# A 16-batch token tower on one core: new step order and PSUM banks, a shorter scattered record, an accumulating scatter of the FFN results, and a one-hot selection for the last batch

## Chip, cores and metric

The kernel runs on one core of one Trainium2 chip. The metric is the device time of the whole program in microseconds; the median of three runs of the kernel before is 886.13 us (885.12 to 887.68).

## What is computed

16 batches of 512 tokens go through an embedding, a gated attention block and a mixture-of-depths FFN. Cut to what matters here:

```python
h = token_embedding(x) * 16                       # 4 tables, each with its projection
a = layernorm(h); a = ln1(a)
qk = silu(a @ Wqk.T); v = silu(a @ Wv.T); gate = silu(a @ Wg.T)
quad_q, lin_q, quad_k, lin_k = rope(qk * gamma + beta)       # 4 heads
attn = relu(quad_q @ quad_k.T / 64 + bias) ** 2              # within groups of 64 tokens
out = gate * (attn @ v + lin_q @ (lin_k.T @ v) / n)
h = h + ln2(out @ Wo.T + bo)
y = layernorm(h)                                  # base of the output
scores = y @ w_router; top = the 256 highest of the batch's 512 tokens
out = h + y;  out[top] += sigmoid(scores[top]) * (gelu(y[top] @ W1) @ W2)
```

So each output row is a base row, `h + y`, and for the 256 selected tokens of a batch a weighted FFN row is added.

## The kernel before

One batch is one step. Each engine has its own instruction list, written out by hand in a function `step(b)` (a loop for steps 2 to 14, and steps 0, 1 and 15 apart), and the engines are coupled by semaphores only. Every large product is made of three products of high and low halves: ScalarE rounds a tile to its high half, VectorE subtracts it to get the low half, TensorE multiplies. Step b holds the attention of batch b, the embedding and first normalisation of batch b+1 (`rows_T`, `embed_mm`, `z_T`), and the selection and FFN of batch b-1 (`selected_T`, `ff1`, `ff2`; the last pieces of `ff2` fall into the next step).

TensorE's names, in the order of a step: `qk`, `vs`, `gates`, `quad`, `score_row`, `kvs`, then `outs(0)` to `outs(3)` (L1201, L1204) with the embedding between them, `selected_T` (L1137), `ff1`, `project` (starts at L1210), and back to `qk`. VectorE takes each `outs(e)` product with the gate (L871) and later subtracts the rounded copy (L873); ScalarE rounds it in between (`gated_hi`, L599).

How a selected token travels: ScalarE makes `y` (`make_y`, L516) and the base row (`make_base`, L525, four instructions, `base` semaphore) of batch b-1. VectorE ranks the tokens. GpSimd scatters the record of each token (y, base, weight, token number: 514 floats) to DRAM by rank (L420). SyncE (SP) then does two things in order for each batch: it stores the base rows to the output (`store_base`, L349), which waits for `base`, and it loads the 256 best records back (`load_selected`, L356), which waits for the scatter. Only then can TensorE transpose them in `selected_T`, ScalarE take `ys_hi` (L570, `take_ys`), VectorE `ys_lo` (L819), and `ff1` start. At the end VectorE computes `final = ffn * weight + base` (L838), and GpSimd writes these rows over the stored ones (L431).

ScalarE's list holds `make_base(b-1)` between `take_gate(b, 1)` and `take_lk(b)`, in the first half of the step. SP's list is four lines:

```python
with sp.Fori(1, BATCHES) as b:
    store_base(b)
    load_selected(b)
```

Of the kernel before, what the change touches and what calls it, by code (L numbers as in the profile page):

```python
# [43 lines left out]
WEIGHT, TOKEN = 2 * D, 2 * D + 1  # L44
REC = 2 * D + 2
# [3 lines left out]
LATE = [("cos", SEQ), ("sin", SEQ)]  # L49
# [4 lines left out]
def build(nc, a, out):  # L54
    ctx = ExitStack()
    with ctx:
# [31 lines left out]
        ident, ln1_w0, head_gain, head_bias, ln1_w, ln1_b, b_qk, b_g, b_1, cos, sin = (  # L88
# [32 lines left out]
        x2 = gate[:, 2:4, :].rearrange("p a (b d) -> p (a b) d", d=D)  # L121
# [15 lines left out]
        base = rec[:, :, D:2 * D]  # L137
        sel = sb("sel", [P, SLOT_TILES, REC])
# [3 lines left out]
        score = sb("score", [P, TILES])  # L142
        ties = sb("ties", [P, 2 * SEQ - P], mybir.dt.bfloat16)
# [10 lines left out]
        final = sb("final", [P, SLOT_TILES, D])  # L154
# [13 lines left out]
        for name, per in dict(  # L168
# [11 lines left out]
            ff1_ps=4, act=8, hid_hi=4, hid_lo=4, ff2_ps=4, final=2, ids=1,  # L180
# [9 lines left out]
        s_const = sem("s_const")  # L190
        s_pos = sem("s_pos")
# [99 lines left out]
        raw_o = sel[:, :, :].rearrange("p k n -> p (k n)")[:, 0:HC * D].rearrange("p (c n) -> p c n", c=HC)  # L291

        rec_flat = rec[:, :, :].rearrange("p t n -> p (t n)")
        rec_half = [rec_flat[:, REC * 2 * i:REC * 2 * i + F] for i in range(2)]
# [12 lines left out]
        FIRST_ROWS, FIRST_H = (0, 5, 6, 7), (1, 2)  # L307
        WARMING = 16
# [59 lines left out]
        def _(pool):  # L368
# [56 lines left out]
            def put_final(b):  # L425
# [3 lines left out]
                pool.tensor_tensor(pool_probe[:, :], one[0:1, :], neg_half[0:1, :], ALU.mult)  # L429
# [38 lines left out]
            root(2, BATCHES - 1)  # L468
            put_final(BATCHES - 2)
            scatter(BATCHES - 1)  # L470
# [4 lines left out]
        def _(sc):  # L475
# [7 lines left out]
            def rows_hi(b, t, bank=0):  # L483
# [70 lines left out]
            def take_v(b, ts):  # L554
                for t in ts:
                    after(sc, "v_ps", b, t)
                    after(sc, "out_ps", b - 1)
                    done(sc.activation(v[:, t, :], ps[:, 2 + t % 2, :], ACT.Silu), "v")  # L558

            def take_gate(b, e):  # L560
# [3 lines left out]
                else:  # L564
                    after(sc, "base", b - 1)
# [41 lines left out]
            def take_kv(b):  # L607
# [3 lines left out]
                done(sc.activation(kv[1][QK:P, :], ps[0:QK, 3, :], ACT.Copy), "kv_hi")  # L611
# [24 lines left out]
            def step(b, first=False, second=False, last=False):  # L636
# [15 lines left out]
                v_hi(b, (2, 3))  # L652
                lq_hi(b)
                take_gate(b, 0)
                take_gate(b, 1)
                if not first:
                    router_tanh(b - 1)
                    make_base(b - 1)
                take_lk(b)
                take_gate(b, 2)  # L660
                take_gate(b, 3)
                if more:
                    rows_hi(b + 1, 0)
                take_kv(b)
                if not first:
                    switch_table(ACT.Gelu_apprx_tanh)
                if more:
                    rows_hi(b + 1, 1)
                gated_hi(b, 0)
                if more:  # L670
                    rows_hi(b + 1, 2)
                    take_h(b + 1, 0)
                gated_hi(b, 1)
                if more:
                    rows_hi(b + 1, 3)
                gated_hi(b, 2)
                if more:
# [3 lines left out]
                gated_hi(b, 3)  # L681
                if last:
                    take_ys(b - 1)
                    for g in range(FC // 2):
# [7 lines left out]
                if not first:  # L692
                    gelu(b - 1, 0)
                    hid_hi(b - 1, 0)
                make_z(b + 1, 0)
                if not first:
                    gelu(b - 1, 1)
                    hid_hi(b - 1, 1)
                zT_hi(b + 1, 0)
                make_z(b + 1, 1)  # L700
                if not first:
                    gelu(b - 1, 2)
                    hid_hi(b - 1, 2)
                    gelu(b - 1, 3)
                zT_hi(b + 1, 1)
# [10 lines left out]
            make_y(BATCHES - 1, 1)  # L716
            router_tanh(BATCHES - 1)
# [8 lines left out]
        def _(ve):  # L726
# [57 lines left out]
            def rows_lo(b, t, bank=0):  # L784
# [48 lines left out]
            def result(b):  # L833
# [30 lines left out]
            def split_kv(b):  # L864
                after(ve, "kv_hi", b)
                done(ve.tensor_tensor(kv[1][0:QK, :], ps[0:QK, 3, :], f32(kv[0][0:QK, :]), ALU.subtract), "kv_lo")

            def take_out(b, e):
                after(ve, "out_ps", b, e)
                after(ve, "gate", b, e)  # L870
                done(ve.tensor_tensor(gate[:, e, :], ps[:, 2 if e % 2 == 0 else 4, :], gate[:, e, :], ALU.mult), "prod")  # L871
                after(ve, "gated_hi", b, e)
# [8 lines left out]
            def tail2(b, p, between=None):  # L881
                after(ve, "rstd1", b)
                after(ve, "h_plus", b)
                for t in (2 * p, 2 * p + 1):
                    done(ve.scalar_tensor_tensor(x2[:, t, :], ps[:, 3 + p, half(t)], mv[1][:, t, 0:1], ln2w_all,  # L885
                                                 ALU.subtract, ALU.mult), "t2")
                for t in (2 * p, 2 * p + 1):
# [3 lines left out]
                if between:  # L891
                    between()
                after(ve, "h2", b, 2 * p + 1)
                normal_stats(2, b, p, lambda t: x2[:, t, :])
                if p == 1:
                    root_arg(2, b, 1.0, EPS)
# [66 lines left out]
            def step(b, first=False, second=False, last=False):  # L963
# [6 lines left out]
                split_v(b, (0, 1))  # L970
                if not first:
                    scores(b - 1, 0)
                    scores(b - 1, 1)
                rope(b, 1)
# [3 lines left out]
                if not first and not second:  # L978
                    result(b - 2)
                split_v(b, (2, 3))  # L980
                split_lq(b)
                take_quad(b)
                if not first:
                    count_higher(b - 1, (0, 1))
                take_lk(b)
                if not first:
                    count_higher(b - 1, (2, 3))
                    make_slot(b - 1)
                    make_weight(b - 1)
# [3 lines left out]
                split_kv(b)  # L993
                if more:
                    rows_lo(b + 1, 1)
                take_out(b, 0)
                if more:
                    rows_lo(b + 1, 2)
                take_out(b, 1)
                if more:  # L1000
                    rows_lo(b + 1, 3)
                    h_stats(b + 1, 0)
                take_out(b, 2)
                if more:
                    if not first:
                        take_ys(b - 1)
                    h_stats(b + 1, 1)
                take_out(b, 3)
# [3 lines left out]
                if last:  # L1012
                    wo_stats(b, 0)
                    take_ys(b - 1)
                    wo_stats(b, 1)
                    tail2(b, 0)
                    split_hidden(b - 1, 0)
                    tail2(b, 1)
                    for g in (1, 2, 3):
                        split_hidden(b - 1, g)  # L1020
# [3 lines left out]
                wo_stats(b, 0)  # L1024
                if not first:
                    split_hidden(b - 1, 1)
                zT_lo(b + 1, 0)
# [4 lines left out]
                tail2(b, 0)  # L1032
                if not first:
                    split_hidden(b - 1, 3)
                tail2(b, 1)
# [8 lines left out]
            result(BATCHES - 2)  # L1044
            count_higher(BATCHES - 1, range(TILES))
# [375 lines left out]
```

## Time and profile before

| | before |
|---|---|
| median of 3 runs | 886.13 us (885.12 to 887.68) |
| profiled execution | 886.27 us, span 884.5 us |
| mean granted clock of TensorE, share of full speed | 0.974 |
| busy share of PE, DVE, ACT, POOL | 90%, 69%, 66%, 34% |
| time from one `qk` to the next in steps 2 to 14 | 50.2 us |

The span is the time between the first and the last instruction; the profiled execution's own time is 1.8 us above it. A busy TensorE is not TensorE at its peak, because matmuls are pipelined: one of 256 columns takes 0.28 us in a row of the trace, while such rows start 0.12 us apart.

### The profile page before, as it was taken

To read this page: it belongs to the slowest core of one execution; us is meant where nothing else is said; L and a number is where in the kernel's file an instruction comes from. 1 tells how busy PE (TensorE), PEld (TensorE's weight loads), DVE (VectorE), ACT (ScalarE), POOL (GpSimd) and SP (SyncE) were. 2 spreads that over 40 slices of the span, in tenths; PEclk is the share of its full clock that TensorE was granted. 3 is DMA by queue.
4 is the path that set the end of the run, shared out by engine and by line. 5 is a ranking of instruction groups with operands and counts; after the bars stand their busy time and mean duration, and the time that the engine had idled before them with its cause. 6 is when DMAs were issued, how large, how long until landed. Compare 5 with 4: busy or idle time off the path is not lost.

```text
span 884.5 us, 16306 instructions
## 1 busy us (share of the span) xinstructions
PE 798.8 (90%) x5249; PEld 698.4 (79%) x5249; DVE 609.7 (69%) x1558; ACT 583.4 (66%) x1079; POOL 301.2 (34%) x335
## 2 busy tenths in 40 slices
PE   8677899999999999999999999998999999998725
PEld 6466697887979797888879798887979788886725
DVE  4777768586776859687676858676675958766531
ACT  3845768585766859585776859576685858576222
POOL 3213225244343415234342415234341424434030
PEclk9899899999999999999999999999999999999968
DMA  6211202212131212213120211213121221312030
GB/s 187 101 49 32 75 25 66 72 38 101 32 107 22 81 36 66 72 32 107 32 94 25 71 55 43 95 32 107 28 79 31 67 71 32 107 32 104 4 107 13
DMA packets 25582, 55.94 MB, mean 63 GB/s; under 512 B 3862, under 2 KB 12630, under 8 KB 25561
## 3 DMA queue, kind: packets, MB, share of 16 engines
q0 software_dynamic: 9920, 32.88, 12.3%
q1 hardware_dynamic: 15640, 22.80, 8.1%
q8 instruction: 11, 0.18, 0.1%
q14 instruction: 11, 0.08, 0.0%
HBM read 26.21 MB, written 29.46 MB: 63 GB/s over the span
## 4 chain that ended last, share of the span: by engine, by line
PE 31%; DVE 24%; ACT 22%; issue 15%; POOL 4%; DMA 2%; ACTq 0%; POOLq 0%; DVEq 0%; SPq 0%
PE ps L273 7%; PE ps L275 7%; PE ps L274 7%; DVE stats L771 5%; ACT rec L525 3%; DVE gate L885 3%; ACT gate L566 3%; DVE gate L889 3%; ACT scaled L550 3%; DVE v_or_gated_lo L873 2%; ACT v_or_gated_hi L599 2%; POOL rstd L398 2%; DVE gate L871 2%; ACT lq_hi_hi L605 2%; PE ps L1079 2%
## 5 line engine op out<-in xcount | busy, mean ns | idle before, releaser
L398 POOL TENSOR_TENSOR rstd<-arg,neg_half 128x4 f32<-128x4 f32 x48 | 56.4, 1176 | 297.4 <-DVE arg L782 297.4
L599 ACT ACTIVATE v_or_gated_hi<-gate 128x512 fp32r<-128x512 f32 x64 | 40.4, 632 | 109.2 <-DVE gate L871 109.2
L273 PE MATMUL ps<-ys_hi,w_hi 128*128 128x256 f32 x256 | 73.4, 287 | 7.5 <-DVE ys_lo L819 7.4
L389 POOL DMA_INDIRECT rows<-in_table,ids_now x68 | 69.5, 1022 | 19.1 <-issue 18.3
L873 DVE TENSOR_TENSOR v_or_gated_lo<-gate,v_or_gated_hi 128x512 fp32r<-128x512 f32 x64 | 44.4, 693 | 44.7 <-ACT v_or_gated_hi L599 44.7
L273 PE MATMUL ps<-w_o_hi,v_or_gated_hi 128*128 128x256 f32 x256 | 73.6, 288 | 0.0
L274 PE MATMUL ps<-w_o_hi,v_or_gated_lo 128*128 128x256 f32 x256 | 73.6, 287 | 0.0
L576 ACT ACTIVATE act<-ps,early 128x256 f32<-128x256 f32 x128 | 52.8, 463 | 31.2 <-PE ps L275 27.9
L275 PE MATMUL ps<-w_o_lo,v_or_gated_hi 128*128 128x256 f32 x256 | 73.2, 286 | 0.0
L1164 PE MATMUL ps<-w_hi,hid_hi 128*128 128x256 f32 x256 | 71.5, 279 | 1.7 <-DVE hid_lo L824 1.7
L1204 PEld LDWEIGHTS ps<-attnT,v 128*128 128x128 f32 x512 | 68.2, 194 | 5.7
L420 POOL DMA_INDIRECT by_rank<-rec,slot x64 | 62.8, 981 | 28.9 <-issue 16.4
L274 PE MATMUL ps<-ys_hi,w_lo 128*128 128x256 f32 x256 | 72.0, 281 | 0.0
L275 PE MATMUL ps<-ys_lo,w_hi 128*128 128x256 f32 x256 | 71.9, 281 | 0.0
L1164 PE MATMUL ps<-w_hi,hid_lo 128*128 128x256 f32 x256 | 71.3, 279 | 0.0
L1164 PE MATMUL ps<-w_lo,hid_hi 128*128 128x256 f32 x256 | 71.3, 279 | 0.0
L1204 PE MATMUL ps<-attnT,v 128*128 128x128 f32 x512 | 68.6, 278 | 0.0
L771 DVE BATCH_NORM_STATS2 stats<-ps 128x6 f32<-128x256 f32 x64 | 24.4, 423 | 62.1 <-PE ps L275 62.1
L273 PE MATMUL ps<-w_proj_hi,rowsT_hi 128*128 128x256 f32 x192 | 58.9, 307 | 2.8 <-DVE rowsT_lo L786 0.9
L273 PEld LDWEIGHTS ps<-ys_hi,w_hi 128*128 128x128 f32 x256 | 48.7, 190 | 10.4 <-issue 6.8
L273 PE MATMUL ps<-w_v_hi,zT_hi 128*128 128x512 f32 x128 | 52.8, 413 | 3.8 <-ACT v L558 2.8
L824 DVE TENSOR_TENSOR hid_lo<-act,hid_hi 128x512 fp32r<-128x512 f32 x64 | 43.1, 675 | 18.7 <-ACT hid_hi L582 18.7
(169 smaller groups left out, 2629.5 us busy)
## 6 DMA issues: line engine op xcount, KB each, us to landing
sel<-by_rank SPq DMA_DIRECT2D x16, 514.0 KB, 3.6
out<-rec SPq DMA_DIRECT2D x16, 512.0 KB, 2.9
rec<-in_w_w SPq DMA_DIRECT2D x4, 512.0 KB, 6.8
rows<-in_table,ids_now POOLq DMA_INDIRECT x68, 3.8
by_rank<-rec,slot POOLq DMA_INDIRECT x64, 2.8
v<-in_w_v SPq DMA_DIRECT2D x1, 512.0 KB, 3.4
v<-in_w_g SPq DMA_DIRECT2D x1, 512.0 KB, 4.4
late<-in_late SPq DMA_DIRECT2D x1, 512.0 KB
```

The source lines that it names most:

```text
L273: eng.matmul(o, lhs[0], rhs[0], start=start, stop=False, skip_group_check=shared)
L274: eng.matmul(o, lhs[1], rhs[0], start=False, stop=False, skip_group_check=shared)
L275: return eng.matmul(o, lhs[0], rhs[1], start=False, stop=stop, skip_group_check=shared)
L389: pool.indirect_dma_start(rows[:, t, 0:ROW], None, a["table"], bass.IndirectOffsetOnAxis(ap=ids_now[:, t:t + 1].bitcast(mybir.dt.uint32), ...
L398: done(pool.tensor_tensor(rstd[i][:, :], arg[i][:, :], neg_half[:, :], ALU.pow), f"rstd{i}")
L420: pool.indirect_dma_start(by_rank, bass.IndirectOffsetOnAxis(ap=slot[:, t:t + 1].bitcast(mybir.dt.uint32), axis=0), rec[:, t, :], None,).t ...
L576: done(sc.activation(act[:, g % 2, TOP * (f % 2):TOP * (f % 2) + TOP], ps[:, 5 + 2 * (g % 2), half(f)], ACT.Gelu_apprx_tanh, bias=b_1[:, f ...
L599: done(sc.activation(gated[0][:, e, :], gate[:, e, :], ACT.Copy), "gated_hi")
L771: done(ve.bn_stats(stats[i][:, t, :], x(t)), f"stat{i}")
L873: done(ve.tensor_tensor(gated[1][:, e, :], gate[:, e, :], f32(gated[0][:, e, :]), ALU.subtract), "gated_lo")
L1164: m = pe.matmul(ps[:, 6, half(k)], hid[i][:, g, slots], w_2[j][:, f, :], start=False, stop=(f == FC - 1 and j == 1), skip_group_check=True)
L1204: m = pe.matmul(ps[:, bank, tok(t)], v[:, t, tok(e)], attnT[:, t, :], start=False, stop=True, skip_group_check=True)
```

## The change

- **Record.** The scattered record loses the base row: 258 floats in place of 514. The base rows get a tile of their own, `base`, which is also the place of `x2` (the step's result before normalisation), so `make_base` works in place, and `tail2` on VectorE waits for the store of the batch before.
- **Accumulating scatter.** `final` is the weighted FFN row alone, and GpSimd's last scatter adds it to the stored base row (`compute_op=ALU.add`).
- **Last batch.** For batch 15 `y` is split into halves, each token's rank is compared with 0 to 255 (`picks`, a one-hot tile), and TensorE multiplies the two (`picked`), in place of the way through DRAM.
- **Step order and banks.** `rows_T` takes banks 7, 0, 7, 0 and `vs` banks 2, 3, 5, 7. `outs` are brought together, `selected_T` stands after `outs(3)`, VectorE's product and subtraction of one `outs` are taken apart (`gate_out`, `split_gated`), the ranking moves up, `tail2` does four tiles at once. `make_base(b-1)` moves behind `gated_hi(b, 2)`. SP's list is not changed.

The core of the diff:

```diff
-WEIGHT, TOKEN = 2 * D, 2 * D + 1
-REC = 2 * D + 2
+WEIGHT, TOKEN = D, D + 1
+REC = D + 2
...
-        base = rec[:, :, D:2 * D]
-        sel = sb("sel", [P, SLOT_TILES, REC])
+        base = sb("base", [P, TILES, D])[:, :, :]
+        x2 = base
...
             def add_ln2b(b):
                 after(pool, "rope", b)
+                after(pool, "v_lo", b)
...
             def scatter(b):
-                after(pool, "base", b)
                 after(pool, "slot", b)
...
-                        final[:, k, :], None,
+                        final[:, k, :], None, compute_op=ALU.add,
...
             def make_base(b):
                 after(sc, "one_plus", b)
-                stored(sc, b - 1)
-                scattered(sc, b - 1)
+                after(sc, "y", b)
...
                 if not first:
                     router_tanh(b - 1)
-                    make_base(b - 1)
...
                 gated_hi(b, 2)
+                if not first:
+                    make_base(b - 1)
                 if more:
                     if not first:
                         take_ys(b - 1)
                     take_h(b + 1, 1)
-                gated_hi(b, 3)
+                    gated_hi(b, 3)
...
-                    done(ve.scalar_tensor_tensor(final[:, k, :], ps[:, 6, half(k)], sel[:, k, WEIGHT:WEIGHT + 1],
-                                                 sel[:, k, D:2 * D], ALU.mult, ALU.add), "final")
+                    done(ve.tensor_scalar(final[:, k, :], ps[:, 6, half(k)], sel[:, k, WEIGHT:WEIGHT + 1], None,
+                                          ALU.mult), "final")
...
-            def tail2(b, p, between=None):
+            def tail2(b, p, pairs=1):
                 after(ve, "rstd1", b)
                 after(ve, "h_plus", b)
+                if p == 0:
+                    stored(ve, b - 1)
...
+            def picked(b):
+                pe.wait_ge(s_y_hi, 1)
+                pe.wait_ge(s_y_lo, 1)
+                after(pe, "act", b - 1)
+                for c in range(DC):
+                    for t in range(TILES):
+                        pe.wait_ge(s_pick, t + 1)
+                        for i in range(2):
+                            m = pe.matmul(ps[:, 7, TOP * c:TOP * c + TOP], y_split[i][:, t, tok(c)], picks[t],
+                                          start=(t == 0 and i == 0), stop=(t == TILES - 1 and i == 1))
+                done(m, "ys_ps")
```

The new order of the step is shown by its instructions. ScalarE (ACT), steps 2 to 14, before, from `gated_hi(b, 1)` to `gated_hi(b, 3)`; `v_or_gated_hi` is a rounded gated tile, `rowsT_hi` and `h` belong to the next batch:

```order
L599 ACTIVATE v_or_gated_hi<-gate 128x512
L218 REGISTER_ALU
L490 ACTIVATE rowsT_hi<-ps 128x384
L599 ACTIVATE v_or_gated_hi<-gate 128x512
L570 ACTIVATE ys_hi<-ps 128x512
L218 REGISTER_ALU
L500 ACTIVATE h<-ps 128x512
L599 ACTIVATE v_or_gated_hi<-gate 128x512
```

The same place of the changed kernel, where `base<-base,shift,one_plus` is `make_base(b-1)`:

```order
L605 ACTIVATE v_or_gated_hi<-gate 128x512
L503 ACT_TABLE_LOAD
L503 ACTIVATE table_probe<-table_probe 1x1
L225 REGISTER_ALU
L499 ACTIVATE rowsT_hi<-ps 128x384
L605 ACTIVATE v_or_gated_hi<-gate 128x512
L533 ACTIVATE base<-base,shift,one_plus 128x256 x4
L576 ACTIVATE ys_hi<-ps 128x512
L225 REGISTER_ALU
L509 ACTIVATE h<-ps 128x512
L605 ACTIVATE v_or_gated_hi<-gate 128x512
```

The table load and the four base instructions now stand between the gated tiles, and the base directly ahead of `ys_hi`, which is the first use of the selected tokens.

SyncE (SP), the loop over batches, before (the store of the base rows, then the load of the selected records):

```order
L349 DMA out<-rec 128x4x256
L233 ISA x2
L356 DMA sel<-by_rank 128x2x514
L360 REGISTER_ALU
L360 COMPARE_AND_BRANCH
```

And in the changed kernel (`by_slot` holds `sel`):

```order
L356 DMA out<-base 128x4x256
L240 ISA
L240 ISA
L363 DMA by_slot<-by_rank 128x2x258
L367 REGISTER_ALU
L367 COMPARE_AND_BRANCH
```

The order of the two is the same; the load has half the bytes.

## Rows read from the trace of the kernel before

**Rows 1.** The page: busy time of each engine, share of the span, instructions

```profile
PE 798.8 (90%) x5249; PEld 698.4 (79%) x5249; DVE 609.7 (69%) x1558; ACT 583.4 (66%) x1079; POOL 301.2 (34%) x335
```

**Rows 2.** Waits of SP's queue: who waited for whom, total us, times, longest

```profile
SPq L349 <- ACT rec L525: 627.8, 16, 49.3
SPq L233 <- DMA by_rank<-rec,slot: 156.5, 16, 11.4
```

**Rows 3.** Timeline of SP in one step: start, duration, engine, line, tiles

```profile
451.81 0.39 SPq L349 DMA_DIRECT2D out<-rec  x1
462.16 0.36 SPq L356 DMA_DIRECT2D sel<-by_rank  x1
```

**Rows 4.** Timeline of PE over one step, outs(0) to outs(0); brackets: idle before, releaser

```profile
406.73 0.50 PE L1201 MATMUL ps<-lq_hi_hi,kv_hi_hi 128*128 128x512 f32 x1 [0.59 <-DVE kv_lo_hi L866]
...
412.91 0.48 PE L1201 MATMUL ps<-lq_hi_hi,kv_hi_hi 128*128 128x512 f32 x1
...
414.32 0.39 PE L273 MATMUL ps<-w_proj_hi,rowsT_hi 128*128 128x256 f32 x1
...
415.80 0.65 PE L1137 MATMUL ps<-early,sel 128*128 128x128 f32 x4
...
433.01 0.50 PE L273 MATMUL ps<-zT_hi,w_qk_hi 128*128 128x512 f32 x1
...
456.93 0.50 PE L1201 MATMUL ps<-lq_hi_hi,kv_hi_hi 128*128 128x512 f32 x1 [0.59 <-DVE kv_lo_hi L866]
```

**Rows 5.** Timeline of ACT in the same step

```profile
449.56 2.07 ACT L525 ACTIVATE rec<-gate,shift,one_plus 128x256 f32<-128x256 f32 x4
...
456.17 1.28 ACT L494 ACT_TABLE_LOAD   x1
...
463.38 0.49 ACT L490 ACTIVATE rowsT_hi<-ps 128x384 fp32r<-128x384 f32 x1 [0.28 <-PE ps L1079]
466.08 0.63 ACT L599 ACTIVATE v_or_gated_hi<-gate 128x512 fp32r<-128x512 f32 x1 [2.21 <-DVE gate L871]
```

**Rows 6.** Timeline of DVE in the same step

```profile
465.39 0.66 DVE L871 TENSOR_TENSOR gate<-ps,gate 128x512 f32<-128x512 f32 x1
```

**Rows 7.** DMA issues: tiles, queue, count, KB each, median us to landing

```profile
sel<-by_rank SPq DMA_DIRECT2D x16, 514.0 KB, 3.6
out<-rec SPq DMA_DIRECT2D x16, 512.0 KB, 2.9
...
v<-in_w_g SPq DMA_DIRECT2D x1, 512.0 KB, 4.4
...
out<-final,sel POOLq DMA_INDIRECT x32, 2.5
...
act<-in_w_qk SPq DMA_DIRECT2D x1, 128.0 KB, 2.6
```

**Rows 8.** Timeline of PE in the last step, from outs(0) to the end of project

```profile
809.83 0.50 PE L1201 MATMUL ps<-lq_hi_hi,kv_hi_hi 128*128 128x512 f32 x1 [2.02 <-DVE kv_lo_hi L866]
...
820.54 0.50 PE L1210 MATMUL ps<-bo_rows,ones 128*128 128x512 f32 x1 [3.40 <-DVE v_or_gated_lo L873]
...
825.24 0.40 PE L1210 MATMUL ps<-bo_rows,ones 128*128 128x512 f32 x1
...
828.35 0.60 PE L1137 MATMUL ps<-early,sel 128*128 128x128 f32 x4
```

**Rows 9.** Windows: stretch, its length, busy time of PE, PEld, DVE, ACT, POOL, PEclk, DMA share, GB/s

```profile
433.00:483.00 50.00, 48.33 (x325) 42.56 (x325) 36.23 (x93) 35.75 (x68) 18.26 (x21) 1.00 0.20 61
821.00:825.00 4.00, 4.00 (x23) 4.00 (x22) 0.00 (x0) 0.00 (x0) 0.00 (x0) 0.57 0.00 0
```

**Rows 10.** Timeline of ACT and DVE at the end of the program

```profile
841.16 2.07 ACT L516 ACTIVATE rec<-gate,shift,rstd 128x256 f32<-128x256 f32 x4
...
860.95 0.60 ACT L570 ACTIVATE ys_hi<-ps 128x512 fp32r<-128x512 f32 x1 [15.05 <-PE ps L1137]
...
845.05 0.74 DVE L913 SCALAR_TENSOR_TENSOR junk<-ps,score,ties 128x512 uint8<-128x512 f32 x1
```

More of the change, by code:

```diff
@@ L142, in build @@
         score = sb("score", [P, TILES])
+        y_split = [x[:, :, :].rearrange("p c n -> p (c n)").rearrange("p (t d) -> p t d", d=D) for x in zT]
+        picks = [rowsT[t // 2][:, t % 2, 0:TOP] for t in range(TILES)]
         ties = sb("ties", [P, 2 * SEQ - P], mybir.dt.bfloat16)
@@ L179, in build @@
             ys_ps=1, ys_hi=1, ys_lo=1,
-            ff1_ps=4, act=8, hid_hi=4, hid_lo=4, ff2_ps=4, final=2, ids=1,
+            ff1_ps=4, act=8, hid_hi=4, hid_lo=4, ff2_ps=4, final=2, probe=1, ids=1,
         ).items():
@@ L428, in put_final @@
                 after(pool, "final", b)
-                pool.tensor_tensor(pool_probe[:, :], one[0:1, :], neg_half[0:1, :], ALU.mult)
+                after(pool, "probe", b - 1)
+                done(pool.tensor_tensor(pool_probe[:, :], one[0:1, :], neg_half[0:1, :], ALU.mult), "probe")
                 for k in range(SLOT_TILES):
@@ L662, in step @@
                 if more:
-                    rows_hi(b + 1, 0)
+                    rows_hi(b + 1, 1)
                 take_kv(b)
+                gated_hi(b, 0)
+                if more:
+                    take_h(b + 1, 0)
+                    rows_hi(b + 1, 2)
+                gated_hi(b, 1)
                 if not first:
@@ L703, in step @@
                     hid_hi(b - 1, 2)
+                make_z(b + 1, 1)
+                zT_hi(b + 1, 1)
+                if not first:
                     gelu(b - 1, 3)
-                zT_hi(b + 1, 1)
                 switch_table(ACT.Silu)
@@ L890, in tail2 @@
                                                  ALU.mult, ALU.add), "h2")
[L891 to L896, printed above, removed]
+                for q in range(p, p + pairs):
+                    after(ve, "h2", b, 2 * q + 1)
+                    normal_stats(2, b, q, lambda t: x2[:, t, :])
+                    if q == 1:
+                        root_arg(2, b, 1.0, EPS)
             def scores(b, p):
@@ L969, in step @@
                     split_lo("o", w_o, raw_o)
-                split_v(b, (0, 1))
+                split_v(b, (0,))
                 if not first:
                     scores(b - 1, 0)
+                split_v(b, (1,))
+                if not first:
                     scores(b - 1, 1)
+                if not first and not second:
+                    result(b - 2)
                 rope(b, 1)
@@ L977, in step @@
                         split_half_lo("w1", c, both(w_1, lambda x: x[:, c:c + 1, :]), raw_1[c])
-                if not first and not second:
-                    result(b - 2)
-                split_v(b, (2, 3))
-                split_lq(b)
[L982 to L989, printed above, removed]
+                split_v(b, (2,))
+                if not first:
+                    count_higher(b - 1, (0,))
+                split_v(b, (3,))
+                if not first:
+                    count_higher(b - 1, (1, 2, 3))
+                    make_weight(b - 1)
+                    make_slot(b - 1)
+                take_lk(b)
+                take_quad(b)
+                split_lq(b)
                 if more:
@@ L992, in step @@
                 mask_quad(b)
-                split_kv(b)
                 if more:
                     rows_lo(b + 1, 1)
-                take_out(b, 0)
+                split_kv(b)
+                gate_out(b, 0)
+                gate_out(b, 1)
+                split_gated(b, 0)
                 if more:
                     rows_lo(b + 1, 2)
-                take_out(b, 1)
+                gate_out(b, 2)
+                if more:
+                    h_stats(b + 1, 0)
+                split_gated(b, 1)
                 if more:
                     rows_lo(b + 1, 3)
-                    h_stats(b + 1, 0)
-                take_out(b, 2)
+                gate_out(b, 3)
+                if more and not first:
+                    take_ys(b - 1)
+                split_gated(b, 2)
                 if more:
-                    if not first:
-                        take_ys(b - 1)
                     h_stats(b + 1, 1)
-                take_out(b, 3)
+                split_gated(b, 3)
                 if first:
@@ L1043, in _ @@
             scores(BATCHES - 1, 1)
-            result(BATCHES - 2)
-            count_higher(BATCHES - 1, range(TILES))
+            split_hidden(BATCHES - 2, 3)
+            ve.wait_ge(s_y_hi, 1)
+            ve.tensor_tensor(y_split[1], y, f32(y_split[0]), ALU.subtract).then_inc(s_y_lo, 1)
+            after(ve, "h_ps", BATCHES - 1)
+            for t in range(TILES):
+                count_higher(BATCHES - 1, (t,))
+                after(ve, "rank", BATCHES - 1, t)
+                ve.tensor_scalar(picks[t], slots, rank[:, t:t + 1], None, ALU.is_equal).then_inc(s_pick, 1)
             make_slot(BATCHES - 1)
             make_weight(BATCHES - 1)
+            result(BATCHES - 2)
             take_ys(BATCHES - 1)
@@ L1130, in gates, with selected_T @@
                 done(m, "gate_ps")
-            def selected_T(b):
+            def selected_T(b, more=True):
                 sel_loaded(pe, b)
+                if more:
+                    after(pe, "rows_lo", b + 2, 2)
                 after(pe, "act", b - 1)
@@ L1194, in outs @@
                 if e == 0:
+                    after(pe, "kv_hi", b)
                     after(pe, "kv_lo", b)
```

137 lines of the change are left out of this document (74 added, 63 removed).

## Prediction

> **What bounds the kernel now.** I read four views. The page [rows 1] shows TensorE (PE) busy for 90% of the span, so a loop step can lose little. PE's timeline of one step [rows 4] gives its shape in three stretches: 9.07 us from the start of `outs(0)` to `selected_T` (406.73 to 415.80), 17.21 to the next `qk` (433.01), and 23.92 to the next `outs(0)` (456.93), 50.2 in all. The bracket there, 0.59 idle for `kv_lo`, shows that PE still waits for VectorE and ScalarE in places, and a better order could take those waits. The third view is the waits of SP's queue [rows 2]: it waits 16 times for the base rows, and then 16 times, 9.8 us each, for the scatter. So before, the selected records are held by the scatter, and the base store has long gone: store at 451.81, load at 462.16 [rows 3]. A step of 50.2 earlier that load lies at 411.96, 3.8 us ahead of `selected_T` at 415.80: just in time. The fourth is the end of the program [rows 10]: 17.7 us lie between the end of `y` (841.16 + 2.07) and `ys_hi` of the last batch (860.95).
>
> **The step after: the selected records now wait for the base.** I count from the start of `outs(0)`, called O. In the changed ScalarE list `make_base(b-1)` stands behind `gated_hi(b, 2)` and directly ahead of `take_ys(b-1)`; SP's list still stores the base before it loads the records; PE needs the records in `selected_T`, directly behind `outs(3)`. The store was issued 10.4 us before the load; now it is issued in the same breath, late.
>
> - `outs(2)` ends at O + 4.5: three times 1.41 (412.91 to 414.32 [rows 4]) and one group of transposes, 0.25.
> - VectorE gates it in 0.66 [rows 6], behind one other subtraction: O + 5.6.
> - ScalarE meanwhile loads its table, 1.28 [rows 5], and a small probe, from about O + 4.7, then `rowsT_hi`, 0.49, then `gated_hi(2)`, 0.63 [rows 5]: O + 7.2.
> - `make_base`, 2.07 [rows 5]: O + 9.25.
> - SP wakes (0.2) and issues the store, 0.39 [rows 3]. The load follows with half its former bytes but behind a 512 KB store. Before, 514 KB took 3.6 us to landing [rows 7], 3.8 with PE's wake-up; I take 3.8 again, the smaller size against the queue ahead of it. `selected_T` starts at O + 13.65.
>
> PE itself is done with `outs(3)` at O + 7.5 (four `outs`, a transpose group, nine embedding products at 0.12, and half a microsecond until `rows_lo(2)` is there). It is held for 6.1 us, and everything behind it on PE with it: the last embedding piece, `ff1`, `project`, `z_T`. ScalarE too waits, in `take_ys`, with `h` and `gated_hi(3)` of the step queued behind.
>
> Bounds of the load: the shortest weight load of a size near it, 128 KB, landed in 2.6, so at least 2.8 with the wake-up; if it starts to move only when the store has landed (2.9 [rows 7]), 2.3 later than I take. The 512 KB weight load that was issued 0.39 behind another one landed in 4.4 [rows 7], which for half the bytes speaks for the middle. The Trainium skill's page "DMA: Bandwidth & Descriptors" (Queues, rings and completion order) says that the transfers of one issuing queue are taken in ring order on each of the 16 engines, and (Anatomy of one DMA) that one costs about 2.0 us plus its bytes at 436 GB/s, fitted on GpSimd's transfers. By it, an estimate, 776 KB would be in 3.8 us after the store's issue, PE awake at O + 13.45, and the sum 3 us lower; no row here shows the pair.
>
> Behind `selected_T` the stretch to `qk` is 17.21 before. Out of it goes `outs(3)` with the waits around it (1.8), in come the embedding piece and the wait for `ys_hi` and `ys_lo` (0.63 for a rounding of this width [rows 5], 0.66 for a subtraction [rows 6], wake-ups; 1.6 in all), and the short waits before `project` and `qk`, some 0.7, go, since the gated tiles and `zT` are ready during the hold: 16.3. The stretch from `qk` to `outs(0)` was ScalarE's and VectorE's list as much as PE's. ScalarE loses 2.07 there, but VectorE keeps all its work and gets one more `rows_lo` before `split_kv`: I take 23.6. So the step has 13.65 + 16.3 + 23.6 = 53.55, which is 3.35 more. The waits that the new order does remove (`kv_lo`, `gated_lo`, the pieces between `outs`) are inside this sum; they come back as one longer wait.
>
> **The clock.** In the last step of before, PE was idle for 3.40 us, and then the granted clock was 0.57 in the 4 us that followed [rows 8, 9]: half of full speed for most of them, 1.2 in place of 2.4 GHz. The first half of `project` took 4.70 (820.54 to 825.24), the second 3.11: 1.6 us lost. In the loop, without such gaps, the clock is 1.00 [rows 9]. With a hold of 6 us in every step I charge 1.5 per step, bounds 0 and 3 (twice this, should the low level last twice as long). The step is 55.0, 4.8 more.
>
> **How many.** `selected_T` stands behind the hold in steps 1 to 14: 14 x 4.8 = 67.
>
> **The last step and the end.** Step 15 has the same hold but no embedding work. There `outs(0)` comes 1.2 earlier; `project`, before at O + 10.7 (809.83 to 820.54 [rows 8]), now waits for the base (O + 8.4), the load and its transposes (O + 13.2), `ys`, and `ff1(0)`, half of it at the low clock: O + 17.6. That is +5.7. Its statistics no longer stand behind `take_ys`: -1.6. The selection by one-hot then runs from the end of the scores, some 2.6 behind the start of `y`: one rounding of the last hidden tile and the low half of `y` (0.7 and, twice as wide, 1.3), then four times a rank of 0.74 [rows 10] with its accumulator read, a comparison and a wake-up, some 1.2 each, then the last ten products of 0.12: `ys_hi` 10.9 behind the start of `y`, where it was 19.8: -8.9. The accumulating scatter is nowhere in this trace; the plain one lands in 2.5 [rows 7]. Nothing makes it quicker, a second trip would at most double it: 0 to +2.5, I take +1, once, since within the loop nobody waits for it. Together -3.8.
>
> **Edits at nothing.** The scatter of half the bytes ends sooner, but the load now waits for the base; were the base early, this would be a gain. `final` as a product alone saves at most a few tenths on VectorE, in a stretch with slack against the hold. `h_plus` on GpSimd now waits for `v_lo`, and the scatter is queued behind it; both end before `outs(0)` has gone far, some 6 us ahead of the base. VectorE's new wait in `tail2` is for a store that lands 14 us earlier. The constants grow by 128 KB at the start: below half a microsecond, hidden behind weights.
>
> **Sum.** Against the profiled execution's own 886.3 (0.1 above the median, 1.8 above its span): 886.3 + 67 - 3.8 = **950 us**.
>
> **Rivals.**
> - *The hold, without the clock* (0.14). For it: the gaps of before inside the loop left the clock whole. Against: 3.4 us idle lowered it in step 15. 886.3 + 14 x 3.35 - 3.8 = 929.
> - *Store and load go one after the other* (0.08). Each step is 2.3 longer: about 983. Against it speaks the 4.4 us of the second weight load.
> - *Faster* (0.10). The removed waits are worth more than the hold. Place: ScalarE and VectorE between `qk` and `outs(0)`. Suppose the load lands in 2.6 and the table load does not delay `gated_hi(2)`: `selected_T` at O + 11.4. This rival decides once the stretch from `qk` falls below 50.2 - 11.4 - 16.3 = 22.5; at 22.0 a step has 49.7, 14 x -0.5 = -7, the last step costs 3.5 in place of 5.7, and without a charge for the scatter the end gives 10.5: 872. For it: ScalarE lost 2.07 us in that stretch. Against: VectorE lost nothing.
>
> **Chances.** My case has 0.66; 0.02 is left for no change (within 0.3%, what a measurement of this kernel can tell). Slower 0.88, faster 0.10, same 0.02. The range runs from 912 (no clock loss, and the load at 2.6, or 14 x 1.2 less) to 983 (one after the other); a clock charge of 2.3 per step is inside it.
>
> **What would show it.** Right: SP's queue waits for the base in each step, hardly for the scatter, with store and load issued within 1 us; PE idle for about 6 us before `selected_T`, released by the load; granted clock clearly below 1.00 in the loop; 55 us per step; at the end `ys_hi` about 11 us behind the start of `y`. Wrong: if the load is issued long after the store, or if PE comes to `selected_T` after the load has landed, my order of events is wrong and the time falls to about 886 or below.

## The result, and the profile after

The changed kernel takes **938.78 us** (median of 4 runs, 937.15 to 940.16), against 886.37 us (885.12 to 887.68) of the kernel before, run beside it. The ratio is 1.059, with a 95% interval of 1.0567 to 1.0614: slower, by 52 us. The forecast was 950, with a range of 912 to 983.

The page of the changed kernel, against [rows 1] and [rows 7]: the span, the busy line, the busiest waiting group of PE (idle time and its releaser at the end of the row), and from the list of DMA issues the two transfers of SP.

```profile
span 936.7 us, 16442 instructions
...
PE 807.7 (86%) x5261; PEld 724.9 (77%) x5261; DVE 605.2 (65%) x1563; ACT 584.3 (62%) x1080; POOL 317.0 (34%) x335
...
L1174 PE MATMUL ps<-early,by_slot 128*128 128x128 f32 x60 | 16.7, 434 | 83.1 <-DMA by_slot<-by_rank 83.1
...
out<-base SPq DMA_DIRECT2D x16, 512.0 KB, 3.1
by_slot<-by_rank SPq DMA_DIRECT2D x16, 258.0 KB, 3.4
```

VectorE and ScalarE have as much to do as before; PE is busy for 8.9 us more and GpSimd for 15.8. The idle time of PE grows by 43.3 of the 52 us. 83.1 us of it stand before the transposes of `selected_T`, and the load of the selected records ends them. It takes 3.4 us to land, behind a store that takes 3.1.

Why the load is late stands in the waits of SP's queue, against [rows 2]:

```profile
SPq L356 <- ACT base L533: 837.4, 16, 62.8
...
SPq L240 <- DMA by_rank<-rec,slot: 10.5, 1, 10.5
```

Before, SP waited 16 times for the base and 16 times for the scatter. Now it waits for the base alone; the scatter counts once, in the last batch. Two issues of SP in one step, against [rows 3]:

```profile
491.38 0.38 SPq L356 DMA_DIRECT2D out<-base  x1
492.05 0.36 SPq L363 DMA_DIRECT2D by_slot<-by_rank  x1
```

The store is followed by the load 0.67 us later, where it was 10.4. ScalarE in the same step, against [rows 5]:

```profile
486.85 1.28 ACT L503 ACT_TABLE_LOAD   x1
...
488.62 0.62 ACT L605 ACTIVATE v_or_gated_hi<-gate 128x512 fp32r<-128x512 f32 x1
489.15 2.06 ACT L533 ACTIVATE base<-base,shift,one_plus 128x256 f32<-128x256 f32 x4
496.49 0.60 ACT L576 ACTIVATE ys_hi<-ps 128x512 fp32r<-128x512 f32 x1 [5.29 <-PE ps L1174]
```

The base ends at 491.21, and 0.17 later SP issues. ScalarE then stands still too, 5.29 us, since its next instruction needs what is being loaded. PE over one step, against [rows 4]:

```profile
427.95 0.39 PE L1251 MATMUL ps<-lq_hi_hi,kv_hi_hi 128*128 128x512 f32 x1
...
440.81 1.11 PE L1174 MATMUL ps<-early,by_slot 128*128 128x128 f32 x4 [5.39 <-DMA by_slot<-by_rank]
...
458.57 0.39 PE L280 MATMUL ps<-zT_hi,w_qk_hi 128*128 128x512 f32 x1
...
482.54 0.39 PE L1251 MATMUL ps<-lq_hi_hi,kv_hi_hi 128*128 128x512 f32 x1
...
489.75 0.28 PE L1254 MATMUL ps<-attnT,v 128*128 128x128 f32 x1
495.34 1.11 PE L1174 MATMUL ps<-early,by_slot 128*128 128x128 f32 x4 [5.32 <-DMA by_slot<-by_rank]
```

The three stretches are 12.86, 17.76 and 23.97: 54.59 in all. The wait of 0.59 for `kv_lo` at `outs(0)` [rows 4] is gone, and one wait of 5.4 has come in. Behind it the granted clock falls (windows, columns as in [rows 9]):

```profile
436.00:441.00 5.00, 0.19 (x1) 0.19 (x2) 0.15 (x1) 0.60 (x2) 0.00 (x0) 0.72 0.52 158
441.00:446.00 5.00, 5.00 (x28) 5.00 (x28) 2.64 (x9) 1.71 (x3) 0.00 (x0) 0.59 0.00 0
446.00:451.00 5.00, 5.00 (x44) 4.96 (x44) 1.80 (x4) 3.88 (x9) 1.55 (x2) 1.00 0.00 0
```

In the 5 us behind the hold PE is busy throughout and starts 28 instructions; in the 5 us after that, 44. The clock column says why: 0.59, most of it at 1.2 GHz, then 1.00, 2.4 GHz.

The end, against [rows 8] and [rows 10]: PE's `selected_T`, `ff1(0)` and `project` of the last step,

```profile
863.58 0.47 PE L1251 MATMUL ps<-lq_hi_hi,kv_hi_hi 128*128 128x512 f32 x1 [1.45 <-DVE kv_lo_hi L880]
...
876.13 1.12 PE L1174 MATMUL ps<-early,by_slot 128*128 128x128 f32 x4 [6.90 <-DMA by_slot<-by_rank]
879.87 0.55 PE L280 MATMUL ps<-ys_hi,w_hi 128*128 128x256 f32 x1 [2.62 <-DVE ys_lo L833]
...
882.57 0.63 PE L1260 MATMUL ps<-bo_rows,ones 128*128 128x512 f32 x1
```

and ScalarE's `y` and `ys_hi` of the last batch:

```profile
900.93 2.06 ACT L525 ACTIVATE rec<-base,shift,rstd 128x256 f32<-128x256 f32 x4
...
911.13 0.60 ACT L576 ACTIVATE ys_hi<-ps 128x512 fp32r<-128x512 f32 x1 [4.97 <-PE ps L1185]
```

From `y` to `ys_hi` are 10.2 us, where 19.8 were: the one-hot selection does its work. `project`, though, starts 19.0 behind `outs(0)`, where it was 10.7.

**Where the time went.** The starts of `qk` cut both spans into pieces. Those of steps 1 and 15, before (the first two lines) and now:

```profile
79.15 0.51 PE L273 MATMUL ps<-zT_hi,w_qk_hi 128*128 128x512 f32 x1 [1.56 <-DVE zT_lo L800]
...
786.00 0.50 PE L273 MATMUL ps<-zT_hi,w_qk_hi 128*128 128x512 f32 x1
...
76.65 0.50 PE L280 MATMUL ps<-zT_hi,w_qk_hi 128*128 128x512 f32 x1 [1.56 <-DVE zT_lo L814]
...
840.95 0.39 PE L280 MATMUL ps<-zT_hi,w_qk_hi 128*128 128x512 f32 x1
```

The first `qk` of step 1 starts at 79.15 before and 76.65 now (-2.5); from there to step 15 it is 706.85 before and 764.30 now (+57.45, 4.1 for each of 14 steps); from step 15's `qk` to the end of the span 98.5 and 95.75 (-2.7). Together +52.2, the difference of the spans.

### The profile page after: what moved, and what is told of

Its sections match the earlier page's. It is cut to its first block and busy times, and to the rows that moved or that the text cites. A ratio compares the mean times of both kernels' runs of the same rounds, so it can differ in the third digit from the quotient of the medians.

```text
span 936.7 us, 16442 instructions
## 1 busy us (share of the span) xinstructions
PE 807.7 (86%) x5261; PEld 724.9 (77%) x5261; DVE 605.2 (65%) x1563; ACT 584.3 (62%) x1080; POOL 317.0 (34%) x335
## 5 line engine op out<-in xcount | busy, mean ns | idle before, releaser
L405 POOL TENSOR_TENSOR rstd<-arg,neg_half 128x4 f32<-128x4 f32 x48 | 64.5, 1344 | 400.7 <-DVE arg L795 400.7
L1174 PE MATMUL ps<-early,by_slot 128*128 128x128 f32 x60 | 16.7, 434 | 83.1 <-DMA by_slot<-by_rank 83.1
L280 PE MATMUL ps<-ys_hi,w_hi 128*128 128x256 f32 x256 | 79.7, 311 | 4.1 <-DVE ys_lo L833 4.1
L1174 PEld LDWEIGHTS ps<-early,by_slot 128*128 128x128 f32 x60 | 10.7, 217 | 86.0 <-DMA by_slot<-by_rank 86.0
L281 PE MATMUL ps<-ys_hi,w_lo 128*128 128x256 f32 x256 | 76.2, 298 | 0.0
L282 PE MATMUL ps<-ys_lo,w_hi 128*128 128x256 f32 x256 | 75.9, 297 | 0.0
L427 POOL DMA_INDIRECT by_rank<-rec,slot x64 | 66.1, 1032 | 27.7 <-issue 15.1
L885 DVE TENSOR_TENSOR gate<-ps,gate 128x512 f32<-128x512 f32 x64 | 44.2, 691 | 47.5 <-PE ps L1254 47.2
L833 DVE TENSOR_TENSOR ys_lo<-ps,ys_hi 128x512 fp32r<-128x512 f32 x16 | 11.1, 691 | 91.9 <-ACT ys_hi L576 91.9
L280 PE MATMUL ps<-w_proj_hi,rowsT_hi 128*128 128x256 f32 x192 | 66.3, 345 | 4.3 <-DVE rowsT_lo L800 4.3
```

What stands on the lines that cost most here:

```text
L280: eng.matmul(o, lhs[0], rhs[0], start=start, stop=False, skip_group_check=shared)
L281: eng.matmul(o, lhs[1], rhs[0], start=False, stop=False, skip_group_check=shared)
L282: return eng.matmul(o, lhs[0], rhs[1], start=False, stop=stop, skip_group_check=shared)
L405: done(pool.tensor_tensor(rstd[i][:, :], arg[i][:, :], neg_half[:, :], ALU.pow), f"rstd{i}")
L427: pool.indirect_dma_start(by_rank, bass.IndirectOffsetOnAxis(ap=slot[:, t:t + 1].bitcast(mybir.dt.uint32), axis=0), rec[:, t, :], None,).t ...
L1174: m = pe.transpose(ps[:, 7, TOP * c + P * k:TOP * c + P * k + P], sel[:, k, tok(c)], ident)
```

## Experiments

The theory: the base is late, SP issues in order, so the load stands behind a store that waits for the base, and PE is held. Rivals: the load is slow because it moves beside the store (then the order of the two on SP, by itself, changes little); the late base costs on ScalarE by itself, since it stands ahead of `ys_hi`; and much of the loss is the clock. The loop step is the time from one `qk` to the next. All kernels are edits of the changed one. The kernel before ran beside them: 888.15 in the first group of runs (`load_first` to `load_first_no_onehot`), 886.71 in the second.

| kernel | us (lowest to highest) | ratio to before, 95% | loop step |
|---|---|---|---|
| as changed | 938.78 (937.15 to 940.16) | 1.059 (1.0567 to 1.0614) | 54.6 |
| load_first | 844.34 (842.73 to 845.23) | 0.9502 (0.9479 to 0.9524) | 48.3 |
| early_base | 837.85 (836.75 to 838.69) | 0.9436 (0.9418 to 0.9455) | 47.8 |
| fill22 | 921.5 (919.94 to 922.9) | 1.0377 (1.0352 to 1.0402) | 53.35 |
| load_first_no_onehot | 858.93 (857.31 to 860.23) | 0.9664 (0.9642 to 0.9686) | 48.3 |
| mid_base | 878.45 (876.54 to 881.05) | 0.9912 (0.988 to 0.9943) | 49.6 and 51.0 |
| load_first_late_base | 837.06 (833.82 to 838.2) | 0.9428 (0.9399 to 0.9456) | 47.8 |
| early_base_2 | 837.01 (835.5 to 838.1) | 0.9439 (0.9416 to 0.9461) | 47.8 |
| early_plain | 832.38 (832.01 to 834.24) | 0.9389 (0.9368 to 0.941) | 47.7 |

### load_first: SP loads before it stores

```diff
-            store_base(0)
             load_selected(0)
+            store_base(0)
             with sp.Fori(1, BATCHES) as b:
-                store_base(b)
                 load_selected(b)
+                store_base(b)
```

> One edit to the changed kernel: SP's list loads the selected records of a batch before it stores that batch's base rows; nothing else. Theory (the hold of TensorE before selected_T, 5.4 us a step, is only the load waiting behind the base store on SP's queue): the load then waits for the scatter, whose last issue ends 1.0 us behind the start of outs(0); selected_T starts at 7.3 us after it, ff1 about 2.8 later since ys_hi still stands behind make_base, the granted clock is 1.00, the step falls from 54.6 to about 48.3 us, and the time to 851 us (845 to 860). Rival A (the new order and banks themselves cost the time, for instance by VectorE's or ScalarE's longer lists): above 886. Rival B (the new order gains nothing, the hold is all): 880 to 890.

844.34 us. The base on ScalarE is as late as before; two lines of SP's list are exchanged, and 94 us are gone. The step is the expected one. The time lies just below the expected range, because the hold of the last step falls too, which the expectation left out: from step 15's `qk` to the end are 89.8 us, where the changed kernel has 95.75. SP in one step:

```profile
441.72 0.36 SPq L363 DMA_DIRECT2D by_slot<-by_rank  x1
447.95 0.38 SPq L356 DMA_DIRECT2D out<-base  x1
```

PE in the same step:

```profile
439.10 0.39 PE L1251 MATMUL ps<-lq_hi_hi,kv_hi_hi 128*128 128x512 f32 x1
...
446.42 0.60 PE L1174 MATMUL ps<-early,by_slot 128*128 128x128 f32 x4
449.11 0.36 PE L280 MATMUL ps<-ys_hi,w_hi 128*128 128x256 f32 x1 [1.02 <-DVE ys_lo L833]
```

The load is out 6.2 us ahead of the store, and `selected_T` follows `outs(3)` without a bracket, 7.32 behind `outs(0)`. So the hold is the order of issue. What the late base costs by itself is the bracket of 1.02 before `ff1`, where `early_base` below has 0.43.

### early_base: the base back in the first half of the step

```diff
                     router_tanh(b - 1)
+                    make_base(b - 1)
...
                 gated_hi(b, 2)
-                if not first:
-                    make_base(b - 1)
```

> One edit to the changed kernel: make_base goes back to its old place in ScalarE's list, behind router_tanh; SP's list stays as it is (store, then load). Theory: the store is then issued some 5 us before the scatter is done, the load no longer waits for it, and ys_hi no longer stands behind make_base either: step about 47.7 us, time 843 us (838 to 856), the same or a little below the kernel with the load first. Rival (ScalarE's 2.07 us in the first half of the step delay the gates and so outs(0)): step 49.8, time about 872.

837.85 us, with SP's list untouched; the step is the expected one, and the time is just under the expected range for the same reason (89.3 us in the last piece). SP in one step:

```profile
429.61 0.38 SPq L356 DMA_DIRECT2D out<-base  x1
437.62 0.36 SPq L363 DMA_DIRECT2D by_slot<-by_rank  x1
```

PE in the same step:

```profile
435.01 0.39 PE L1250 MATMUL ps<-lq_hi_hi,kv_hi_hi 128*128 128x512 f32 x1
...
442.33 0.60 PE L1173 MATMUL ps<-early,by_slot 128*128 128x128 f32 x4
444.43 0.36 PE L280 MATMUL ps<-ys_hi,w_hi 128*128 128x256 f32 x1 [0.43 <-DVE ys_lo L832]
```

The step has 7.32, 16.51 and 23.97 us. Either end of the chain (the base early, or the load first) removes the hold, so both links are needed for it. The load alone lands in 2.7 us (median; 3.4 in the changed kernel): directly behind the store it takes 0.7 longer, of a hold of 5.4, and the rival of the slow load keeps that much. `early_base_2`, the same kernel again, gave 837.01.

> The kernel with make_base at its old place once more, beside the next one: 838 us (835 to 841).

### fill22: the hold stays, PE is kept busy in it

```diff
             def selected_T(b, more=True, fill=0):
+                if fill:
+                    after(pe, "final", b - 1)
+                    for _ in range(fill):
+                        pe.matmul(ps[:, 6, :], ones[:, :], bo_rows[:, :], start=True, stop=True,
+                                  skip_group_check=True)
                 sel_loaded(pe, b)
```

> One edit to the changed kernel: before it waits for the selected records TensorE does 22 matmuls of 512 columns into a free bank, 5.1 us at full clock, so that it is busy during the hold; the hold itself stays. Theory (the low granted clock behind the hold is a cost of its own): granted clock 1.00 in the loop, selected_T to qk falls from 17.8 to about 16.2 us, time about 917 us (912 to 925). Rival (the clock hides behind the waits of the other engines, or the low clock costs nothing here): 938, unchanged.

921.5 us. The products go into a bank that is free at this place and are used by nothing. PE's rows at the hold:

```profile
427.54 5.26 PE L1171 MATMUL ps<-bo_rows,ones 128*128 128x512 f32 x22
433.21 0.66 PE L1179 MATMUL ps<-early,by_slot 128*128 128x128 f32 x4 [0.41 <-DMA by_slot<-by_rank]
```

A window of 60 us around it:

```profile
430.00:490.00 60.00, 57.98 (x384) 51.15 (x383) 38.16 (x98) 37.74 (x70) 19.60 (x20) 1.00 0.20 51
```

`selected_T` still waits for the load, but the granted clock stays at 1.00 and the step is 53.35, 1.24 shorter. 14 times that is 17.4 us; the spans, 936.7 and 919.0, differ by 17.7. That is the clock's share of the loss; nearly all of the rest is the wait itself.

### mid_base: the base between the two places

```diff
                 gated_hi(b, 0)
+                if not first:
+                    make_base(b - 1)
...
                 gated_hi(b, 2)
-                if not first:
-                    make_base(b - 1)
```

> The changed kernel with make_base moved up by half the way, from behind gated_hi(2) to behind gated_hi(0); SP's list stays store, then load. Theory (each step is held for as long as the base is late): the base is ready 3.7 us earlier behind the start of outs(0), the load lands as outs(3) ends, the hold before selected_T is below 1 us, but ScalarE's next pieces come 2.07 later; step about 49.3 us, time 859 us (850 to 868), between 837.85 with the base at its old place and 938.78 with it behind gated_hi(2). Rival (only the place at the very end matters, any earlier one gives all back): 838 to 845.

878.45 us, well above the expected 859 (850 to 868), though most of the hold is gone. Two delays stand side by side in a step. The load is still issued directly behind the store, and the store is still late:

```profile
463.69 0.38 SPq L356 DMA_DIRECT2D out<-base  x1
464.36 0.36 SPq L363 DMA_DIRECT2D by_slot<-by_rank  x1
```

With the 3.3 that it takes here (median) the load lands at 467.66. And the 2.07 us of the base now stand on ScalarE ahead of `rowsT_hi`, and PE waits for what is made from it:

```profile
465.09 0.38 PE L280 MATMUL ps<-w_proj_hi,rowsT_hi 128*128 128x256 f32 x1 [1.90 <-DVE rowsT_lo L800]
...
467.69 0.66 PE L1174 MATMUL ps<-early,by_slot 128*128 128x128 f32 x4
```

`selected_T` shows no wait for the load only because PE comes to it as late as the load lands: 9.05 behind `outs(0)` (458.64), where `early_base` has 7.32. Either delay alone would put it there: the load lands 1.7 behind those 7.32, and PE waits 1.90 for `rowsT_lo`, where `early_base` has 0.24. Together they cost 1.8 us in each step (49.6 against 47.8 of `early_base`, and near the expected 49.3); which of them it is, this run doesn't show.

And 9 of the 14 steps take not 49.6 but about 51.0; that is the clock, which the expectation left out. Over a whole step it is 0.97 in eight of the nine and 0.93 in the first, and 1.00 in all five short ones. 14 x 1.8 and 9 x 1.4 make 38 of the 41 us between the two kernels. Two windows of 5 us in a long step (the first two lines) and the same two in a short one:

```profile
408.84:413.84 5.00, 3.51 (x28) 3.14 (x26) 2.27 (x4) 3.77 (x8) 0.19 (x1) 1.00 0.08 30
413.84:418.84 5.00, 4.60 (x24) 4.46 (x25) 3.51 (x9) 2.57 (x5) 0.00 (x0) 0.68 0.51 154
...
459.68:464.68 5.00, 3.51 (x28) 3.15 (x26) 2.26 (x4) 3.76 (x8) 0.19 (x1) 1.00 0.08 30
464.68:469.68 5.00, 4.32 (x32) 3.94 (x32) 4.18 (x11) 3.41 (x7) 0.00 (x0) 1.00 0.49 154
```

PE was busy for 3.51 of 5 us in both. In one step the clock falls to 0.68 behind that, in the other it stays at 1.00. What decides between the two isn't seen in these rows.

### load_first_late_base: the load first, and the base behind everything

```diff
-                store_base(b)
                 load_selected(b)
+                store_base(b)
...
-                if not first:
-                    make_base(b - 1)
                 if more:
...
                     gated_hi(b, 3)
+                    if not first:
+                        make_base(b - 1)
                 if last:
                     take_ys(b - 1)
                     gated_hi(b, 3)
+                    make_base(b - 1)
```

> The changed kernel with the load ahead of the store on SP, and make_base behind gated_hi(3), so that neither SP nor take_ys stands behind it. Theory (with the load first, 844 us, what is left of the loss is ys_hi behind make_base, 1.0 us of idle before ff1): ff1 starts as early as with the early base, but gelu comes later by up to 2 us on ScalarE: 842 us (836 to 849). Rival (the late base is free once nothing stands behind it): 836 or below.

837.06 us, the same as with the early base (837.85 and 837.01), and the same loop step. It lies at the low end of the expected range: a later gelu costs nothing that shows, so the rival, a late base that is free, comes nearer. Nothing waits for the base before the store then, and ScalarE has 2 us to spare at this place, which it has not ahead of `ys_hi` (`load_first`, 48.3). The rival of ScalarE is therefore a matter of the place: nothing here, 0.5 us per step there. In `mid_base` it is not told apart from the late load.

### load_first_no_onehot: the last batch through DRAM again

```diff
-            picked(BATCHES - 1)
+            selected_T(BATCHES - 1, more=False)
...
+            result(BATCHES - 2)
+            count_higher(BATCHES - 1, range(TILES))
...
-            result(BATCHES - 2)
```

The edit stands on top of `load_first`. The split of `y`, the comparisons into `picks` and their waits are left out with it, and GpSimd writes batch 14's rows before it scatters batch 15, as in the kernel before; the last scatter and load carry the batch instead.

> The kernel with the load first, and the last batch selected the old way: scatter by rank, load, transposes, no one-hot, and GpSimd's and VectorE's order at the end as in the kernel before. Theory: the end is longer by the way through DRAM, 19.8 against 10.2 us from the start of y to ys_hi: 9 to 10 us above the kernel with the load first. Rival (the records of the last batch are needed for weight and row number anyway, so the end waits for them in both): within 3 us of it.

858.93 us, 14.6 more than `load_first`, where 9 to 10 were expected. From `y` (806.73) to `ys_hi` (831.96) are 25.2, against 10.5 there and 19.8 in the kernel before [rows 10]. The first rank says why it is more than before:

```profile
815.20 0.88 DVE L849 TENSOR_SCALAR by_slot<-ps,by_slot 128x256 f32<-128x256 f32 x2 [5.33 <-PE ps L1204]
815.99 0.74 DVE L927 SCALAR_TENSOR_TENSOR junk<-ps,score,ties 128x512 uint8<-128x512 f32 x1
```

The ranks start 9.3 us behind `y`, before 3.9 (845.05 and 841.16), because VectorE first finishes batch 14, for which it waits 5.33. So this edit prices the one-hot (14.7 from `y` to `ys_hi`) together with a late place of the ranks. With the ranks early, as in the kernel before, the DRAM way takes 9.6 more than the one-hot of the changed kernel (19.8 and 10.2); that compares two kernels that differ in more, and no run has this one edit alone.

### early_plain: without the accumulation

```diff
-                        final[:, k, :], None, compute_op=ALU.add,
+                        final[:, k, :], None,
```

On top of `early_base`. It leaves out the addition, so the selected rows lack their base.

> The same with a last scatter that does not add, compute_op left out: the selected rows of the output then hold the weighted FFN row without the base. It prices the accumulating scatter. Theory (its cost is at the end alone, 1.58 in place of 0.98 us to issue, twice, and a later landing; in the loop nobody waits for it): 1.5 to 2.5 us less, all of it behind the last final. Rival (GpSimd's longer issues delay the scatter and the gathers in the loop): 0.3 us or more a step, 5 us or more in all.

832.38 us, against 837.01 for `early_base_2` beside it. The last scatter in the timeline of GpSimd, of `early_base_2`:

```profile
827.76 1.56 POOL L439 DMA_INDIRECT out<-by_slot  x1 [0.31 <-issue]
```

of `early_plain`:

```profile
826.51 0.96 POOL L439 DMA_INDIRECT out<-by_slot  x1 [0.30 <-issue]
```

and the same scatter in the list of DMA issues, of `early_base_2`:

```profile
out<-by_slot POOLq DMA_INDIRECT x32, 3.9
```

and of `early_plain`:

```profile
out<-by_slot POOLq DMA_INDIRECT x32, 2.4
```

With the addition an issue takes 0.6 more and a landing 1.5 more. The steps don't feel it: from the `qk` of step 1 to that of step 15 it is 668.3 and 668.0. From the start of the last `final` (824.10 and 823.43) to the end of the span it is 10.9 and 9.0: 1.9 us, once. (Counted from the `qk` of step 15 the whole end differs by 1.1 only, 88.8 and 87.7, since `final` starts 0.8 later there without the addition.) Of the 4.6 between the medians the two profiled runs show 2.6, and 1.2 of these lie before step 1, where the edit changes nothing; the rest stays open.

## Why the prediction was right, and where it was off

The mechanism is the one that was forecast: base late, store and load issued together, PE held by the load, a lower clock behind the hold. `load_first` and `early_base` show the chain by breaking it at either link, and `fill22` separates the clock from the wait. The sizes:

| step of the prediction | forecast | measured |
|---|---|---|
| base ends, from `outs(0)` | 9.25 | 8.67 |
| issue of the store to `selected_T` | 4.2 | 3.96 |
| `selected_T`, from `outs(0)` | 13.65 | 12.8 |
| PE's wait before `selected_T` | 6.1 | 5.4 |
| `selected_T` to `qk`, clock included | 17.8 | 17.76 |
| of it the clock | 1.5 | 1.24 |
| `qk` to `outs(0)` | 23.6 | 23.97 |
| step | 55.0 | 54.59 |
| 14 steps, more than before | 67 | 57.45 |
| step 0 and start | 0 | -2.5 |
| last step and end | -3.8 | -2.7 |

- **Base and load.** The base came 0.6 earlier. The table load starts 4.3 behind `outs(0)` (486.85) and not 4.7, and neighbours on ScalarE overlap in the rows: the base follows the start of the gated tile by 0.53 (488.62 to 489.15), though that tile's row has 0.62. The load took 3.3 from its issue to `selected_T` and not 3.8, but was issued 0.67 behind the store and not 0.39. How the two transfers share the queue stands in the packets of the trace: in the step shown, the store's (1024 bytes each) start between 492.30 and 494.10, the load's (1032 bytes) between 493.93 and 494.93. So the load's data move directly behind the store's, from 1.9 after the load's issue (1.0 in `early_base`), but they do not wait until the store has landed, at 494.5. Each takes only a little longer than alone (store 3.1 and 2.9, load 3.4 and 2.7). Had the load started only behind the landing, `selected_T` could not have come 3.96 behind the store's issue, since 2.9 and 2.7 make 5.6; that rival (983) is out, though the data do go in turn. The Trainium skill's page "DMA: Bandwidth & Descriptors" (Anatomy of one DMA) gave, as the estimate in the prediction, a start 4.0 behind the store's issue. The trace agrees with it here, 3.96. (The two are 770 KB and not the prediction's 776, which leaves the estimate as it is.)
- **The clock.** 1.24 per step by `fill22`, so the rival without it (929) is out too. That the whole stretch from `selected_T` to `qk` came out to 0.04 is luck in part: without the clock it takes 16.5 in `fill22` (433.21 to 449.70), and I had 16.3.
- **The rival of faster.** It needed a stretch from `qk` to `outs(0)` below 22.5; it is 23.97 in the changed kernel and in `early_base` alike. The step without the hold, though, was in the prediction's own figures: 7.5 + 16.3 + 23.6 = 47.4, and `early_base` has 47.8.
- **14 steps.** This term was off most, by 9.6. 5.7 of it are the step after (54.59 and not 55.0). The other 4 are the kernel before: I multiplied with 50.2, but its 14 steps take 706.85, 50.49 each. The steps from 79.15 and from 583.64 last 52.1 and 51.8: in the one the granted clock is 0.93, in the other SP issues the load 12.0 behind the store and not 10.4 (602.43 and 614.45), and PE waits 1.77 for it.
- **Step 0.** It has no selected records and so no hold, and shows the new order alone: from its `qk` to the next 51.2 before and 49.1 now (49.0 in `early_base`). I had set it to nothing, though the new order that I counted on in the other steps holds in it too.
- **Last step and end.** `outs(0)` 1.2 earlier as forecast; `project` 19.0 behind it and not 17.6, for two reasons: all twelve products of `ff1(0)` ran at the low clock (2.70; with half of them at it, as I had, some 2.0), and `ff1(0)` itself began only 2.62 behind the transposes, since VectorE made the low half of the last gated tile (from 878.43) before `ys_lo` (from 879.04), for which PE waits; from `project` to `y` 2.3 less and not 1.6; the one-hot -9.6 and not -8.9; from `ys_hi` to the end +2.1 and not +1, nearly all of it the accumulating scatter (1.9).

So of the change as made, the place of `make_base` costs some 101 us (938.8 to 837), and all its other parts together give 49 (886 to 837): 38 in 14 steps of 2.7, 2.3 before step 1, 9.2 at the end. Which of these parts gives the 2.7 no run shows. One of them is in the rows: with the base early the load lands 2.0 ahead of `selected_T` (437.62 and 2.7, against 442.33), where before it came just in time.

## What to carry to other kernels

When an instruction moves, look at the queue that waits for it, and read what stands behind the waiting entry: here a store that no one needed soon held a load that everyone needed. On a queue that issues in order, put first what is waited for first; then the producer of the rest may stand late at no cost (`load_first_late_base`). And price a hold with the slower clock behind it, nearly a quarter more here (1.24 on 5.4).

## What was not expected of the hardware

- The accumulating scatter keeps GpSimd for 1.58 us per issue (median of 32 in `early_base_2`) and not 0.99 (`early_plain`), and lands in 3.9 and not 2.4.
- A load issued 0.67 behind a store on the same queue moves its data directly behind the store's, without waiting for the landing: both are there about 4.0 behind the store's issue, where 2.9 and 2.7 one after the other would be 5.6.
- In `mid_base` PE stands still for the same 1.90 us in a long and in a short step. Behind it the granted clock fell in nine of the 14 steps (to 0.68 over 5 us in the one shown) and stayed at 1.00 in five, at 1.4 us per step. A short wait can therefore cost nearly twice its length (1.8 alone, 3.2 with the clock).
